# Causal attention kernel on eight cores: queries left unnormalised until the exponentials, a third query tile summed by DVE

## The chip, the cores and the metric

One Trainium2 chip with its eight cores. All run the same program, each on its own four of the 32 sequences, with a copy of all weights. The time is device microseconds of the slowest core. A core has five engines with queues of their own, which run in order: TensorE (PE, its weight loads shown as PEld), VectorE (DVE), ScalarE (ACT), GpSimd (POOL), and SyncE (SP), which issues the transfers. They meet through semaphores.

## The reference

For each sequence of 256 tokens with 256 features the network adds four parts to x: a cross attention, two layers of a local attention with a feed-forward part, a convolved attention and a gated feed-forward part, each behind a layer norm. The change lies in the two layers. Cut to what matters:

```python
h = shift_token(x); q, k, v = split(h @ wqkv)        # 8 heads of 64
q = l2norm(q) * q_scale                               # t / clip(norm(t), 1e-12) per token and head
k = l2norm(k) * k_scale
q, k = rotary_xpos(q, k)          # t*cos*s + rotate_half(t)*sin*s  (k: /s)
sim = (q * 8) @ k.T               # window of 128: own and previous block, causal
o = softmax(masked sim) @ v
x = x + o @ wo                    # then shift, layer norm, gelu feed-forward, add
```

The factor 1/norm of a query is one number per token and head. It multiplies a whole row of sim, so it can be applied before the scores or inside the exponential.

## The kernel before, in words

A core works in two steps of two sequences (s = 0, 1), and in each step on four tiles of 128 tokens (t = 0 to 3, NT = 4). In a step the stages are cross attention, layer 0, layer 1, convolved attention, gated part. The change touches the front of each layer, so it occurs four times in a run. The order of every engine is written out by hand; every hand-over is a wait on a semaphore count.

The front of a layer has two parts. I call the first the rotation, the second the attention.

**Rotation.** TensorE projects queries, keys and values tile by tile (`tokens_of`, L576 and L579) into banks of PSUM. r counts the eight query and key tiles: r = 2t is the query of tile t, r = 2t + 1 its key.
- ACT: `squares(r)` squares the bank into `sq` (L1324), `norms(r)` takes the root of the head sums (L1332); between them it copies values (L1340) and turned tiles (`turn_qk`, L1312 and L1315). Its list is squares 0, 1, norms 0, features, squares 2, norms 1, squares 3, values 0, norms 2, squares 4, norms 3, turned tile 0, squares 5, norms 4, values 1, squares 6, norms 5, turned tile 1, squares 7, norms 6, values 2, norms 7, the table for Exp, turned tile 2, values 3.
- DVE: in iteration r it sums the squares of r + 2 by heads into `ss` (L1899), then for r + 1 takes the reciprocal (L1905), scales the bank by it into `qn` (L1910) and multiplies that by the cosines into `qa` (L1915). In iterations 5, 6 and 7 it also does the softmax input of the first three groups (`local_softmax`, L1889).
- POOL: for each r it multiplies the half-swapped `qn` by the sines into `qb` (L2251) and adds `qb` to `qa` (L2255). For the two r in LATE, the query and key of the last tile, DVE does the sum instead (L1923).
- TensorE turns `qa` (L831), ACT copies it to QT2 and KT2.

`qn` and `qb` have two halves, one for queries and one for keys, so tile t + 1 can be written when tile t has been read; `qa` has four. In the program's view the three are pieces of two larger buffers, so the profile shows `qn`, `qb` and `sq` as h_cols and `qa` as o_cols, and the score and probability tiles as e_cols.

**Attention.** There are twelve groups of scores (two for an even tile with four heads of 128 columns, four for an odd one with two heads of 256). For group u TensorE computes scores (L934); DVE adds the mask and takes the minimum into `mx`, since the cosine and sine tables of queries carry a minus sign (L1889); ACT takes `exp(mx - score)` head by head (L1258); TensorE turns the four blocks (L956), ACT copies them (L1264), TensorE multiplies by the values (L972), DVE divides by the sums (L1779, L1781). Between groups ACT casts five pieces of the weights of the feed-forward part (L1233), and after each POOL forms its low part by a subtraction (L2205).

POOL's two-operand instructions elsewhere (L2205, L2269) and DVE's small products (L1687) serve below only as rows.

Of the kernel before, what the change touches and what calls it, by code (L numbers as in the profile page):

```python
# [55 lines left out]
LATE = (2*NT-2,2*NT-1)  # L56
# [36 lines left out]
def bass_cross_local_conv_mix_kernel(nc, a, out):  # L93

    with ExitStack() as ctx:
# [156 lines left out]
        mx = sb("mx", [P, ER, 4])  # L252
        mx1 = sb("mx1", [P, E1R, 4])
# [105 lines left out]
        def bank_of(key):  # L359
            return bank[place[now[0], key][0]]  # L360
# [53 lines left out]
        e2_ready, p2_ready, pt2_ready = signal("e2_ready", DEPTH * len(LOCAL)), signal("p2_ready", DEPTH * len(LOCAL)), signal("pt2_ready", DEPTH * len(LOCAL))  # L414
# [14 lines left out]
        qn_ready, qa_ready = signal("qn_ready", DEPTH * NT * 2), signal("qa_ready", DEPTH * NT * 2)  # L429
# [58 lines left out]
        def _(pe):  # L488
# [13 lines left out]
            for s in range(UNROLL):  # L502
# [310 lines left out]
                for l in L:  # L813
# [20 lines left out]
                    def tokens_of(i, t):  # L834
                        reader = (v2_ready, l * NT + t) if i == 2 else (qn_ready, l * 2 * NT + 2 * t + i)
                        qkv_tokens((("q2", "k2", "v2")[i], l, t), reader, i * INNER)
# [85 lines left out]
                    def local_scores(n):  # L922
# [6 lines left out]
                        for i, h in enumerate(heads):  # L929
                            for par in range(2):  # L930
                                key = ("s2", l, n + par)
                                b = take(key, (e2_ready, l * len(LOCAL) + n + par)) if i == 0 else bank_of(key)
# [272 lines left out]
        def _(act):  # L1205
# [5 lines left out]
            for s in range(UNROLL):  # L1211
# [92 lines left out]
                for l in L:  # L1304
# [12 lines left out]
                    def squares(n):  # L1317
# [3 lines left out]
                        act.wait_ge(full_of(key), full_at(key, it))  # L1321
                        if t >= 1:
                            act.wait_ge(ss_sum, due(ss_sum, it, l * 2 * NT + n - 2))
                        f(sq[:, i, :], bank_of(key)[:, :], ACT.Square).then_inc(sq_ready, 1)  # L1324

                    def norms(n):
# [3 lines left out]
                        if t >= 1:  # L1330
                            act.wait_ge(qn_ready, due(qn_ready, it, l * 2 * NT + n - 2))
# [42 lines left out]
                    for u in range(len(LOCAL) + 1):  # L1374
                        if u < len(LOCAL):
                            heads = len(local_groups(LOCAL[u][0])[0][1])
                            exponentials(u, l * len(LOCAL) + u, heads, 512 // heads, e2_ready, p2_ready, sign=-1.0)
# [172 lines left out]
        def _(dve):  # L1550
# [27 lines left out]
            for s in range(UNROLL):  # L1578
# [300 lines left out]
                for l in L:  # L1879
                    def local_softmax(u):  # L1880
# [9 lines left out]
                        last.then_inc(e2_ready, 1)  # L1890

# [3 lines left out]
                    for r in range(-2, 2 * NT):  # L1895
# [4 lines left out]
                        if 0 <= r + 1 < 2 * NT:  # L1900
                            t, i = divmod(r + 1, 2)
                            b = bank_of((("q2", "k2")[i], l, t))
                            dve.wait_ge(full_of((("q2", "k2")[i], l, t)), full_at((("q2", "k2")[i], l, t), it))
                            dve.wait_ge(nrm_ready, due(nrm_ready, it, base + r + 1))
                            v.reciprocal(rr[:, i, :], rr[:, i, :]).then_inc(rr_ready, 1)  # L1905
                            dve.wait_ge(rr_ready, own(rr_ready, it))
                            q4 = qn[:, i, :].rearrange("p (h d) -> p h d", h=H2)
                            if r + 1 >= 2:
                                dve.wait_ge(qb_ready, due(qb_ready, it, base + r - 1))
                            stt(q4, wide(rr[:, i, :], [P, H2, HD2], 2), 1e12, b[:, :].rearrange("p (h d) -> p h d", h=H2), ALU.min, ALU.mult).then_inc(qn_ready, 1)  # L1910
                            dve.wait_ge(qn_ready, own(qn_ready, it))
                            if t >= 2:
                                dve.wait_ge(full_of((("qT", "kT")[i], l, t - 2)), full_at((("qT", "kT")[i], l, t - 2), it))
                            q3 = qa[:, (r + 1) % 4, :].rearrange("p (h d) -> p h d", h=H2)
                            tt(q3, q4, wide(rotl[:, l, t % 2, 2 * i, :], [P, H2, HD2], 1), ALU.mult).then_inc(qa_ready, 1)  # L1915
# [258 lines left out]
        def _(pool):  # L2174
            g = nc.gpsimd
            g.memset(half[:], -0.5)
            g.memset(one[:], 1.0).then_inc(half_set, 1)
# [8 lines left out]
            for s in range(UNROLL):  # L2186
# [310 lines left out]
```

## Time and profile before

| | |
|---|---|
| two runs | 802.83 and 824.05 us, median 813.44 |
| profiled execution | 800.14 us |
| its span, first to last instruction of a core | 780.3 to 798.4 us (core 3 slowest) |
| busy on core 3 | PE 723.9 us (91%), DVE 541.8 (68%), ACT 441.2 (55%), POOL 418.9 (52%) |

The span leaves out what lies before the first and after the last instruction (1.7 us). Busy shares are means over stages with different limits; a busy PE is not a PE at its peak, and an instruction that waits inside its engine counts as busy.

### The profile page before, as it was taken

The page shows a single profiled execution, that of the slowest core. Times are in us where ns is not written, and L with a number is a line of the kernel's source. Part 1 is how long each engine was busy: PE and PEld are TensorE (multiplying, and loading weights), DVE is VectorE, ACT ScalarE, POOL GpSimd, SP SyncE. Part 2 cuts the span into 40 slices and gives each one's busy share as a digit, 9 for nine tenths or more (in the row PEclk, how much of TensorE's full clock was granted, in tenths as well). Part 3 has the DMA queues.
Part 4 walks back from the last instruction along what each step waited for, and adds up shares of the span by engine and source line. Part 5 has one row for each costly group of instructions (what it writes and reads, how often), then busy time and mean ns, then how long its engine had stood idle before and what let it go on. Part 6 is the DMA issues. An engine that isn't in the chain of part 4 may idle for free.

```text
span 798.4 us, 14887 instructions; the slowest of 8 cores (780.3 to 798.4 us)
## 1 busy us (share of the span) xinstructions
PE 723.9 (91%) x5242; PEld 607.4 (76%) x5242; DVE 541.8 (68%) x1653; ACT 441.2 (55%) x993; POOL 418.9 (52%) x459
## 2 busy tenths in 40 slices
PE   5889999978889986999999897999889999999986
PEld 5567798766778866888787576798769988888855
DVE  4788756558756764677667979565775667766745
ACT  1454774235764443666564645955477454676662
POOL 5765652437632644676532939526665237766610
PEclk8888888879999989999999999999999999999979
DMA  8910202012202058775300000100300214775300
GB/s 168 296 39 1 80 1 80 1 48 91 80 2 75 1 127 221 182 153 123 82 15 1 28 1 19 62 2 1 138 2 2 55 59 115 187 159 115 76 1 26
DMA packets 68258, 58.16 MB, mean 73 GB/s; under 512 B 6344, under 2 KB 65112, under 8 KB 68184
## 3 DMA queue, kind: packets, MB, share of 16 engines
q1 hardware_dynamic: 68184, 57.21, 27.8%
q8 instruction: 42, 0.69, 0.3%
q14 instruction: 32, 0.26, 0.1%
HBM read 49.59 MB, written 7.61 MB: 72 GB/s over the span
## 4 chain that ended last, share of the span: by engine, by line
PE 27%; DVE 13%; issue 7%; ACT 5%; POOL 2%; POOLq 0%; DVEq 0%; ACTq 0%
PE bank L1115 9%; PE bank L1128 2%; ACT e_cols L1258 2%; PE bank L561 1%; PE bank L972 1%; DVE h_cols L1910 1%; PE bank L592 1%; PE bank L1091 1%; DVE ss L1899 1%; PE bank L1052 1%; PE bank L1119 1%; PE bank L872 1%; DVE mx L1787 1%; PE bank L718 1%; POOL h_parts L2269 1%
## 5 line engine op out<-in xcount | busy, mean ns | idle before, releaser
L1115 PE MATMUL bank<-qk_cols,o_cols 128*128 128x129 f32 x1024 | 130.3, 280 | 5.1 <-DVE mx L2101 3.6
L1115 PEld LDWEIGHTS bank<-qk_cols,o_cols 128*128 128x128 f32 x1024 | 121.5, 194 | 10.5 <-issue 5.0
L2287 POOL TENSOR_TENSOR o_cols<-h_cols 128x256 f32<-128x256 f32 x128 | 77.4, 625 | 85.5 <-PE bank L1119 65.4
L1258 ACT ACTIVATE e_cols<-e_cols,mx 128x256 f32<-128x256 f32 (+1 forms) x256 | 107.9, 480 | 11.6 <-DVE mx L1889 10.3
L1264 ACT COPY e_cols<-bank 128x512 f32<-128x512 f32 (+1 forms) x144 | 83.4, 579 | 47.1 <-PE bank L1128 17.4
L2093 DVE TENSOR_TENSOR e_cols<-bank,third 128x512 f32<-128x512 f32 x64 | 44.2, 690 | 48.4 <-ACT third L1487 48.4
L2269 POOL TENSOR_TENSOR h_parts<-h_cols,o_parts 128x256 fp32r<-128x256 f32 x48 | 35.6, 752 | 71.4 <-ACT o_parts L1410 71.3
L2251 POOL TENSOR_TENSOR h_cols<-h_cols,rotl 128x512 f32<-128x512 f32 x32 | 55.8, 1745 | 30.9 <-DVE h_cols L1910 30.9
L480 POOL TENSOR_TENSOR o_cols<-h_cols 128x512 f32<-128x512 f32 x62 | 71.2, 1148 | 0.0
L2192 POOL TENSOR_TENSOR rstd<-rstd,half 128x2 f32<-128x2 f32 x20 | 14.0, 702 | 86.6 <-DVE rstd L1721 86.6
L2205 POOL TENSOR_TENSOR low_w<-raw_w,high_w 128x1408 fp32r<-128x1408 f32 (+1 forms) x16 | 40.3, 2519 | 32.8 <-ACT high_w L1233 32.8
L1486 ACT COPY third<-bank 128x256 f32<-128x256 f32 x64 | 23.9, 373 | 56.7 <-PE bank L1115 56.0
L2054 DVE TENSOR_TENSOR h_cols<-bank,keepT 128x512 f32<-128x512 f32 x64 | 44.0, 690 | 14.2 <-PE bank L1052 9.0
L972 PEld LDWEIGHTS bank<-V,e_cols 128*128 128x128 f32 x384 | 48.6, 199 | 4.7 <-issue 3.2
L972 PE MATMUL bank<-V,e_cols 128*128 128x65 f32 x384 | 51.8, 282 | 0.0
L1404 ACT ACTIVATE h_cols<-bank,w_b 128x256 f32<-128x256 f32 (+1 forms) x48 | 22.7, 474 | 50.3 <-PE bank L595 49.8
L592 PE MATMUL bank<-F_high,low_w 128*128 128x256 f32 x176 | 48.6, 298 | 0.3 <-DVE xin L1587 0.3
L2101 DVE CUSTOM_DVE_ANT_0 e_cols<-e_cols,bank 128x256 f32<-128x256 f32 x128 | 48.6, 416 | 0.0
L592 PE MATMUL bank<-F_high,high_w 128*128 128x256 f32 x176 | 46.9, 287 | 0.0
L1983 DVE SCALAR_TENSOR_TENSOR h_cols<-bank,w_b,h_cols 128x256 f32<-128x256 f32 (+1 forms) x48 | 22.5, 478 | 31.9 <-ACT h_cols L1404 31.8
L576 PE MATMUL bank<-high_qkv,F_high 128*128 128x512 f32 x96 | 41.3, 430 | 0.0
L1128 PE MATMUL bank<-w_ident,e_cols 128*128 128x128 f32 x256 | 39.3, 276 | 1.6 <-ACT e_cols L1264 1.6
(294 smaller groups left out, 1928.5 us busy)
## 6 DMA issues: line engine op xcount, KB each, us to landing
qk_cols<-tap_rows SPq DMA_DIRECT2D x64, 260.0 KB, 3.6
raw_qkv<-in_L_ffn_wqkv SPq DMA_DIRECT2D x4, 1536.0 KB, 7.3
raw_w<-in_w1p SPq DMA_DIRECT2D x4, 1408.0 KB, 11.6
key_parts<-qk_parts SPq DMA_DIRECT2D x16, 256.0 KB, 3.9
qk_parts<-query_parts SPq DMA_DIRECT2D x26, 128.0 KB, 2.8
qk_parts<-key_parts SPq DMA_DIRECT2D x26, 128.0 KB, 3.3
raw_w<-in_w2p SPq DMA_DIRECT2D x4, 768.0 KB, 12.9
raw_wo<-in_L_ffn_wo SPq DMA_DIRECT2D x4, 512.0 KB, 7.4
```

Of the source, the lines that this page charges most:

```text
L480: return op(S4[:, u % DR, 0:4:3].rearrange("p e j q -> p j q e"), kept[:, :, 0:T].rearrange("p j (q e) -> p j q e", e=2), kept[:, :, 2:T + ...
L592: mm(out, w["w1"][:, k, cols], F_high[:, k, bb, 1:T + 1], start=k == 0 and w is LOW, stop=False)
L972: last = mm(zs[h // 4][:, (h % 4) * (HD2 + 1):(h % 4 + 1) * (HD2 + 1)], PT[:, (u - 1) % PR, blk * P:(blk + 1) * P], V2[:, kt, h, :], start ...
L1115: last = mm(b[:, lo:lo + P + 1], S4[:, (u + 1) % DR, n, jt, :], band[:, (u + 1) % BR, n, jt:jt + P + 1][:, ::-1], start=j == 0 and jt == 0 ...
L1128: last = tp(b[:, (jt * 2 + i2) * P:(jt * 2 + i2 + 1) * P], E[:, (u - 1) % ER, i2 * T + jt * P:i2 * T + (jt + 1) * P], ident[:])
L1258: last = f(e, e, ACT.Exp, bias=mx[:, u % ER, g:g + 1], scale=sign)
L1264: copy(PT[0:rows, u % PR, :], bank_of(key)[0:rows, :]).then_inc(probs_turned, 1)
L2054: tt(S0[:, n % SR, :, 1:T + 1], b[:, :].rearrange("p (j i) -> p j i", j=2), keepT[:], ALU.mult).then_inc(s0_ready, 1)
L2093: tt(e, wide(bank_of(("c3m", n))[:, 0:T], [P, 2, T], 1), third[:], ALU.add).then_inc(pq_ready, 1)
L2101: last = v.tensor_tensor_reduce(e[:, i, :], e[:, i, :], bank_of(("c3o", n))[:, i * T:(i + 1) * T], 1.0, HUGE, ALU.add, ALU.min, mx[:, n % ...
L2251: g.tensor_tensor(b4, q4, wide(sines, [P, H2, 2, HD2 // 2], 1), ALU.mult).then_inc(qb_ready, 1)
L2287: last = g.tensor_tensor(S4[:, u % DR, n], after, middle, op)
```

## The change

- Queries are no longer normalised before the rotation. ACT copies the query's bank into the query half of `qn` ahead of its square, and POOL takes its sine product from there. DVE's cosine product for a query reads the bank itself; the scaling of the bank (L1910) remains for keys alone.
- The query's factor, min(1/norm, 1e12) times -1, goes into `rq`, 128x8, one small DVE instruction for a tile.
- The minima of a group are multiplied by `rq` into `bias`, one small DVE instruction for a group. The exponentials read `rq` as ACT's scale operand, and `bias`.
- LATE has a third entry, r = 4, the query of tile 2: its sum is DVE's.
- Signals follow: ACT's copy of a query waits until POOL's sine product of the query before has been made; a query's bank is free after DVE's cosine product.

The diff, cut to its core:

```diff
-LATE = (2*NT-2,2*NT-1)
+LATE = (2 * NT - 4, 2 * NT - 2, 2 * NT - 1)
+        bias = sb("bias", [P, ER, 4])
+        minus = sb("minus", [P, H2])
+        rq = sb("rq", [P, NT, H2])
...
+                def local_exponentials(l, u):
+                    t, g = LOCAL[u]
+                    heads = local_groups(t)[g][1]
+                    width = 512 // len(heads)
+                    act.wait_ge(e2_ready, due(e2_ready, it, 2 * (l * len(LOCAL) + u) + 1))
+                    for i, h in enumerate(heads):
+                        e = E[:, u % ER, i * width:(i + 1) * width]
+                        last = f(e, e, ACT.Exp, bias=bias[:, u % ER, i:i + 1], scale=rq[:, t, h:h + 1])
+                    last.then_inc(p2_ready, 1)
...   (ACT, squares)
+                        if i == 0:
+                            if t >= 1:
+                                act.wait_ge(qb_ready, due(qb_ready, it, l * 2 * NT + n - 2))
+                            copy(qn[:, 0, :], bank_of(key)[:, :]).then_inc(qc_ready, 1)
...   (DVE, local_softmax)
+                        if g == 0:
+                            dve.wait_ge(rq_ready, due(rq_ready, it, l * NT + t))
+                        dve.wait_ge(e2_ready, due(e2_ready, it, 2 * (l * len(LOCAL) + u)))
+                        n = len(heads)
+                        stt(bias[:, u % ER, 0:n], mx[:, u % ER, 0:n], -1.0, rq[:, t, heads[0]:heads[-1] + 1:2], ALU.mult, ALU.mult).then_inc(e2_ready, 1)
...   (DVE, rotation)
+                            if i == 0:
+                                if t >= 2:
+                                    dve.wait_ge(full_of(("qT", l, t - 2)), full_at(("qT", l, t - 2), it))
+                                tt(q3, b, wide(rotl[:, l, t % 2, 0, :], [P, H2, HD2], 1), ALU.mult).then_inc(qa_ready, 1)
+                                dve.wait_ge(nrm_ready, due(nrm_ready, it, base + r + 1))
+                                v.reciprocal(rr[:, 0, :], rr[:, 0, :]).then_inc(rr_ready, 1)
+                                dve.wait_ge(rr_ready, own(rr_ready, it))
+                                stt(rq[:, t, :], rr[:, 0, :], 1e12, minus[:], ALU.min, ALU.mult).then_inc(rq_ready, 1)
+                            else:
...   (keys as before)
...   (POOL)
-                        pool.wait_ge(qn_ready, due(qn_ready, it, l * 2 * NT + r))
+                        source = (qc_ready, kn_ready)[i]
+                        pool.wait_ge(source, due(source, it, l * NT + t))
```

## Rows read from the trace of the kernel before

**Rows 1.** Table of cores: span and mean granted TensorE clock, the slowest core.
```profile
core 3: 798.4 us, clock 0.941
```
**Rows 2.** Single lines, whole run: count, ns min/median/max, first and last start.
```profile
L2251 POOL TENSOR_TENSOR h_cols<-h_cols,rotl x32: 1717/1739/1807, 69.0 to 587.6; 128x512 f32<-128x512 f32 x32
L1910 DVE SCALAR_TENSOR_TENSOR h_cols<-rr,bank x32: 686/687/689, 68.3 to 586.8; 128x512 f32<-128x512 f32 x32
L1905 DVE RECIPROCAL rr<-rr x32: 180/188/203, 68.0 to 586.6; 128x8 f32<-128x8 f32 x32
L1899 DVE TENSOR_REDUCE ss<-h_cols x32: 668/674/687, 66.9 to 582.7; 128x8 f32<-128x512 f32 x32
L1246 ACT ACTIVATE F_high<-bank,w_b,w_g x16: 556/563/570, 126.2 to 635.0; 128x256 fp32r<-128x256 f32 x16
L1404 ACT ACTIVATE h_cols<-bank,w_b x48: 457/475/477, 131.2 to 645.5; 128x256 f32<-128x256 f32 x40, 42x256 f32<-42x256 f32 x8
```
**Rows 3.** Busy time by stretch, third occurrence; behind PE to POOL granted clock, DMA.
```profile
470.00:500.00 30.00, 25.31 (x140) 19.63 (x139) 28.44 (x66) 15.16 (x38) 22.07 (x15) 1.00 0.10 28
499.00:515.00 16.00, 14.69 (x124) 12.29 (x123) 9.34 (x59) 15.34 (x33) 8.71 (x3) 1.00 0.18 77
```
**Rows 4.** POOL in order of time: start, duration, instruction, idle time ahead and releaser.
```profile
475.58 1.81 POOL L2251 TENSOR_TENSOR h_cols<-h_cols,rotl 128x512 f32<-128x512 f32 x1 [2.87 <-DVE h_cols L1910]
...
478.72 1.73 POOL L2251 TENSOR_TENSOR h_cols<-h_cols,rotl 128x512 f32<-128x512 f32 x1
480.53 1.26 POOL L2255 TENSOR_TENSOR o_cols<-o_cols,h_cols 128x512 f32<-128x512 f32 x1
481.75 1.74 POOL L2251 TENSOR_TENSOR h_cols<-h_cols,rotl 128x512 f32<-128x512 f32 x1
...
484.81 1.75 POOL L2251 TENSOR_TENSOR h_cols<-h_cols,rotl 128x512 f32<-128x512 f32 x1
...
490.93 1.74 POOL L2251 TENSOR_TENSOR h_cols<-h_cols,rotl 128x512 f32<-128x512 f32 x1
...
496.38 1.72 POOL L2251 TENSOR_TENSOR h_cols<-h_cols,rotl 128x512 f32<-128x512 f32 x1 [0.67 <-DVE h_cols L1910]
...
507.11 3.18 POOL L2205 TENSOR_TENSOR low_w<-raw_w,high_w 128x1408 fp32r<-128x1408 f32 x1 [1.40 <-ACT high_w L1233]
```
**Rows 5.** DVE in order of time, third occurrence.
```profile
480.78 1.56 DVE L1915 TENSOR_TENSOR o_cols<-h_cols,rotl 128x512 f32<-128x512 f32 x1
...
496.28 0.69 DVE L1915 TENSOR_TENSOR o_cols<-h_cols,rotl 128x512 f32<-128x512 f32 x1
...
498.58 0.28 DVE L1889 CUSTOM_DVE_ANT_0 e_cols<-bank,w_causal 128x128 f32<-128x128 f32 x1
...
507.73 0.08 DVE L1889 DVE_READ_ACCUMULATOR2_ANT mx<- 128x1 f32 x1
```
**Rows 6.** ACT in order of time, third occurrence.
```profile
479.68 0.60 ACT L1324 ACTIVATE h_cols<-bank 128x512 f32<-128x512 f32 x1 [0.69 <-PE bank L579]
...
499.54 1.28 ACT L1258 ACTIVATE e_cols<-e_cols,mx 128x128 f32<-128x128 f32 x4 [1.63 <-DVE mx L1889]
...
507.96 0.56 ACT L1264 COPY e_cols<-bank 128x512 f32<-128x512 f32 x1
508.43 0.91 ACT L1258 ACTIVATE e_cols<-e_cols,mx 128x256 f32<-128x256 f32 x2
...
529.69 1.02 ACT L1246 ACTIVATE F_high<-bank,w_b,w_g 128x256 fp32r<-128x256 f32 x2 [0.24 <-PE bank L544]
```
**Rows 7.** The chain of waits, late in that attention: start, us, what.
```profile
525.66 1.79 PE bank L972 x16
```
**Rows 8.** A small DVE product beside POOL (two POOL instructions in a row), and alone.
```profile
276.89 1.46 POOL L2269 TENSOR_TENSOR h_parts<-h_cols,o_parts 128x256 fp32r<-128x256 f32 x2
277.65 0.86 DVE L1687 TENSOR_TENSOR qk_cols<-qk_cols,km 4x144 f32<-4x144 f32 x1
282.01 0.29 DVE L1696 TENSOR_TENSOR qk_cols<-qk_cols,km 4x144 f32<-4x144 f32 x1
```

More of the change, by code:

```diff
@@ L428, in bass_cross_local_conv_mix_kernel @@
         rr_ready = signal("rr_ready", DEPTH * NT * 2)
-        qn_ready, qa_ready = signal("qn_ready", DEPTH * NT * 2), signal("qa_ready", DEPTH * NT * 2)
+        qc_ready, kn_ready, rq_ready = (signal(n, DEPTH * NT) for n in ("qc_ready", "kn_ready", "rq_ready"))
+        qa_ready = signal("qa_ready", DEPTH * NT * 2)
         qb_ready = signal("qb_ready", DEPTH * NT * 2)
@@ L931, in local_scores @@
                                 key = ("s2", l, n + par)
-                                b = take(key, (e2_ready, l * len(LOCAL) + n + par)) if i == 0 else bank_of(key)
+                                b = take(key, (e2_ready, 2 * (l * len(LOCAL) + n + par))) if i == 0 else bank_of(key)
                                 rows = slice(HD2 * par, HD2 * par + HD2)
@@ L1330, in norms @@
                         if t >= 1:
-                            act.wait_ge(qn_ready, due(qn_ready, it, l * 2 * NT + n - 2))
+                            done = (rq_ready, kn_ready)[i]
+                            act.wait_ge(done, due(done, it, l * NT + t - 1))
                         f(rr[:, i, :], ss[:, i, :], ACT.Sqrt).then_inc(nrm_ready, 1)
@@ L1375, in _ @@
                         if u < len(LOCAL):
-                            heads = len(local_groups(LOCAL[u][0])[0][1])
-                            exponentials(u, l * len(LOCAL) + u, heads, 512 // heads, e2_ready, p2_ready, sign=-1.0)
+                            local_exponentials(l, u)
                         if u >= 1:
@@ L1906, in _ @@
[L1906 to L1911, printed above, removed]
@@ L1912, in _ @@
-                            if t >= 2:
-                                dve.wait_ge(full_of((("qT", "kT")[i], l, t - 2)), full_at((("qT", "kT")[i], l, t - 2), it))
-                            q3 = qa[:, (r + 1) % 4, :].rearrange("p (h d) -> p h d", h=H2)
-                            tt(q3, q4, wide(rotl[:, l, t % 2, 2 * i, :], [P, H2, HD2], 1), ALU.mult).then_inc(qa_ready, 1)
+                            q3 = qa[:, (r + 1) % 4, :].rearrange("p (h d) -> p h d", h=H2)
+                            if i == 0:
[7 more added lines that the diff above has]
+                            else:
+                                dve.wait_ge(nrm_ready, due(nrm_ready, it, base + r + 1))
+                                v.reciprocal(rr[:, 1, :], rr[:, 1, :]).then_inc(rr_ready, 1)
+                                dve.wait_ge(rr_ready, own(rr_ready, it))
+                                k4 = qn[:, 1, :].rearrange("p (h d) -> p h d", h=H2)
+                                if t >= 1:
+                                    dve.wait_ge(qb_ready, due(qb_ready, it, base + r - 1))
+                                stt(k4, wide(rr[:, 1, :], [P, H2, HD2], 2), 1e12, b, ALU.min, ALU.mult).then_inc(kn_ready, 1)
+                                dve.wait_ge(kn_ready, own(kn_ready, it))
+                                if t >= 2:
+                                    dve.wait_ge(full_of(("kT", l, t - 2)), full_at(("kT", l, t - 2), it))
+                                tt(q3, k4, wide(rotl[:, l, t % 2, 2, :], [P, H2, HD2], 1), ALU.mult).then_inc(qa_ready, 1)
@@ L2176, in _ @@
             g.memset(half[:], -0.5)
+            g.memset(minus[:], -1.0)
             g.memset(one[:], 1.0).then_inc(half_set, 1)
```

9 lines of the change are left out of this document (4 added, 5 removed).

## The prediction

> **What bounds the kernel now.** I read the table of cores first: the slowest takes 798.4 us, with a mean granted clock of 0.941 of the full 2.4 GHz [rows 1]. The program is the same on all eight, so a delay in the order of work reaches every one. The change touches one stage that occurs four times: two steps by two layers, 32 of POOL's sine products in all, 1717 to 1807 ns each, the first at 69.0 us and the last at 587.6 [rows 2]. The third, 470 to 515 us, is the one I cost, and I multiply by four. In its first 30 us TensorE is busy 25.3 us, DVE 28.4, ACT 15.2 and POOL 22.1; in the 16 us from 499 ACT is busy 15.3 and TensorE 14.7; the granted clock is 1.00, the 2.4 GHz level, in both [rows 3].
>
> The first part is the rotation. Its POOL queue is what to see [rows 4]: sine product (1.74 us), sum (1.28 us), sine product, with no gap, eight tiles in a period of about 3.03 us; the only hole is 0.67 us ahead of the last. I call the products M0 to M7 and the sums A0 to A5 (even: query of tile 0 to 3, odd: key). POOL sets this pace. DVE looks as busy, but a part of that is waiting: its cosine product takes 0.69 us when it starts with POOL's instruction and 1.56 us when it starts 0.25 us after one; it then ends 0.55 us after POOL's does (482.34 and 481.79) [rows 4, 5]. An instruction of DVE with one operand in PSUM takes 0.69 us whatever POOL does (686 to 689 ns in 32) [rows 2]. So two SBUF operands on DVE wait for a running POOL instruction.
>
> The second part is the attention proper. ACT runs back to back there: exponentials, copies of turned tiles, casts of weights [rows 6]. It starts late for one reason: the second group's exponentials stand 1.63 us for DVE, which is behind the last POOL product [rows 5, 6]. From some 515 us on TensorE is the bound, the chain of waits going through its matmuls (1.79 us for 16 of them, say) [rows 7], so a delay up to there goes straight to the end.
>
> **The change part by part, for one layer.** No DMA is moved, and TensorE's list is the same.
>
> *Head start.* The query copy runs on ACT when the bank is full, where POOL now stands 2.87 us for DVE, until 475.58 [rows 4]. But A0 still needs DVE's product, and M1 the normalised key, which on DVE stays behind the same head sums and one 0.69 us product. Today POOL gets to M1 about 0.3 us after the key is there, since A0 comes between; that much can go: minus 0.35, from zero to the whole 2.87 if nothing stopped POOL there [rows 4].
>
> *The copy's wait.* The query half of the copy buffer is single: ACT's copy of tile t waits until POOL's product of tile t-1 has read it. For tile 1 that is long done. For tile 2 the copy, now free to be taken near 479.7 (where the square is [rows 6]), waits for the end of M2, some 483.2. Queued behind it on ACT are its own square, the next square root and copies of turned tiles; on DVE the head sum of tile 2 stands ahead of the scaling of key 1, and M3 waits for that. From the end of M2: copy 0.47 (a copy of that size is 0.56, less the overlap of 0.09 that back-to-back rows show), square 0.60, head sum 0.59 (0.67 less overlap), reciprocal 0.19, scaling 0.69, 0.15 for five hand-overs (an estimate; POOL's sum starts 0.08 after the product that it waits for): 2.7 us [rows 2, 4, 6]. Now M3 starts 1.32 us after M2 ends, A2 being all that lies between [rows 4]. Cost: 1.4.
>
> *The third query sum on DVE.* A4 leaves POOL (1.28 us). But the copy of tile 3 waits for M4, and by the same loop M5 starts 2.7 us after M4 ends, where now it is 1.3: POOL has nothing to do in the time that was freed. Cost again 1.4, and the removal earns nothing. On DVE the sum (0.69 alone) meets M5 and ends 0.55 after it.
>
> *The small products.* The query factor (128x8) and each group's bias (128x4) are DVE instructions with two SBUF operands. Is a small one held as a large one is? The nearest row is a 4x144 product: 0.86 us beside a POOL instruction, 0.29 alone [rows 8]. I take it that it is. At the end of the loop DVE does, from the start of M5: the sum, until 0.55 past M5's end (2.3), head sum and query product (1.3), reciprocal (0.1), factor, held by M6 (on POOL from 3.0 on, M5 and A5 ahead of it) until 4.8, softmax group 0.94 (498.58 to 499.54 now, with the start of its exponentials), its bias 0.2 (a 128x8 reciprocal is 0.19 [rows 2]), reciprocal and scaling 0.9: M7 at 6.8 against 5.45 now [rows 4]. Cost 1.35; without the hold 0.35 [rows 2, 4, 5, 6]. The bias of the second group puts 0.2 more ahead of its exponentials. Together the second exponentials start 4.0 us later (minus 0.35, 1.4, 1.4, 1.35, 0.2); 2.9 if small ones are not held.
>
> The 16 copies themselves (9.0 us of ACT) lie in ACT's idle half; the 16 scalings saved (0.69 each) lie on DVE, which does not set the pace. Both count nothing but through the waits above.
>
> *The scale operand.* An exponential now reads a scale per partition besides its bias. A pair of ACT instructions with both takes 1.02 us against 0.91 for a pair of exponentials of the same size with a bias alone: 0.05 each; single durations of 563 against 475 ns give 0.09 [rows 2, 6]. From the second group to the eighth 20 exponentials run on an ACT without slack: 1.0 to 1.8 us, and I take 1.0, since spacing, not duration, counts on a full engine. The Trainium skill, "ScalarE: Activation LUTs", section "What ACT_TABLE_LOAD costs", has about 93 ns for each pointer operand; by that this term would be 1.9 us, and the total some 3.5 us more.
>
> *The biases in the attention.* When ACT ends a cast of weights, POOL starts a subtraction of 3.18 us, and ACT goes on to exponentials [rows 4, 6]. Counting groups from 0, DVE is through with groups 4 and 5 at 507.81 [rows 5], so with two biases of 0.2 the one for group 5 would be issued at about 508.0, under the subtraction of 507.11 to 510.29, and ACT wants it at 508.43 [rows 6]. As the rows stand ACT loses 1.9; were the instruction caught at the start of the subtraction, 3.2. I take 2.6; nothing if small ones are not held. The other four subtractions meet biases that ACT needs later, or TensorE's stretch.
>
> Sum for a layer: 4.0 + 1.0 + 2.6 = 7.6 us; by four 30.4. The profiled execution took 800.14 us: 830.5, say 831. It is 0.3% below the quicker of the two runs shown (802.83); the other was 824.05, and their median 813.44 is the mean of one of each.
>
> **Rivals.**
> *Small products pass beside POOL.* Then 2.9 + 1.0 to 1.8, near 4.0 to 4.9 a layer: 816 to 820. For it: the only small row is a single instruction [rows 8]. Against: it is a clear one, three times its length.
> *The head start holds (faster).* If ACT's copies were never late, POOL would start M0 2.9 us sooner, lose 1.28 with A4 and the hole of 0.67: 4.9 a layer, 780.6 in all. It decides at the copy of tile 2: taken before M2 ends, the gain stands; after it, it is gone. The wait is written in the code, and M2 cannot start before A1 ends, so little speaks for it.
> *POOL is held as well.* M1, M3, M5 and M7 are each released together with a two-operand product of DVE. If POOL then waited for DVE as DVE waits for POOL, each would lose the 0.55 us that such a product needs once it has its operands: 2.2 a layer, 8.8 in all, 839. Against: M7 starts 0.10 us after such a product and takes 1.72 us all the same [rows 4, 5]. The Trainium skill, "SBUF — State Buffer", section "Who interferes with whom", has it that whichever is issued first holds the shared pair of ports for its whole instruction and the other blocks fully; of this the trace agrees with DVE's side and does not show POOL's.
> *The loop's loss is taken up.* If the loop still ends where it does now, since POOL has one sum less (1.28 per layer against one late copy of 1.4) and the second copy is no later than the first, only operands and small products remain, 1 to 2 us a layer: 804 to 808, no change that counts.
> *The clock falls.* TensorE's waits for the turned keys grow with each late product. The row of this stage holds 1.00 with TensorE busy 25.3 of 30 us [rows 3]. If a stretch at the 1.2 GHz level followed each loop, of the 14.7 us of matmuls in the next 16 a quarter to a third would be done twice as slowly, 3.7 to 4.9 us a layer: 845 to 850.
>
> **How the numbers follow.** Forecast (826 to 836) 0.42; POOL held as well (836 to 843) 0.10; small ones pass 0.22; taken up 0.14; head start 0.06; clock 0.06. Less than about 2% a measurement of this kernel cannot tell from no change; on 800.14 that is 816. Slower: 0.42 + 0.10 + 0.20 + 0.06 = 0.78 (a tenth of the 0.22 falls under 816); within 2%: 0.14 + 0.02 = 0.16; faster: 0.06. For 8 in 10 the range reaches from the middle of the taken-up case, 806, to the clock case, 850.
>
> **What would show it.** In the changed profile: ACT's query copies of tiles 2 and 3 with idle time of about 4 us ahead of them, released by POOL's product; POOL idle 1.4 us ahead of M3 and 2.7 ahead of M5; DVE idle over 3 us ahead of the head sums of tiles 2 and 3; bias products of 0.2 us, and some of 1 to 3 us where POOL runs; exponentials 50 to 90 ns longer; ACT waiting for a bias in mid attention. It is wrong if POOL's line stays without gaps, if the bias products never grow, or if the stages lengthen by less than 3 us each.

## The result, and the profile after

Eleven runs of the changed kernel have a median of 855.64 us (841.29 to 901.77), ten of the kernel before 806.45. Ten of those eleven fell in a disturbed state, in which the cores of one die, or of both, run longer at a lower clock; medians here and below count such runs, ratios leave them out. The ratio is 1.0553, 95% interval 1.043 to 1.0675. The profiled execution took 838.1 us, 38 more than that of before, and a later set of four (the ninth run below) gives 841.49 beside 797.41, ratio 1.0574, interval 1.0522 to 1.0626. Slower, as forecast, but by 38 to 44 us and not 31.

I read the changed kernel on its slowest core, third occurrence of the rotation and attention, and measure both profiles from the start of M1, POOL's first key product. Table of cores:

```profile
core 7: 836.0 us, clock 0.924
```

POOL in order of time (start, duration, instruction, idle time ahead and what ended it):

```profile
489.25 1.26 POOL L2287 TENSOR_TENSOR h_cols<-h_cols,rotl 128x512 f32<-128x512 f32 x1
...
495.73 1.80 POOL L2287 TENSOR_TENSOR h_cols<-h_cols,rotl 128x512 f32<-128x512 f32 x1 [1.49 <-DVE h_cols L1945]
...
498.83 1.29 POOL L2287 TENSOR_TENSOR h_cols<-h_cols,rotl 128x512 f32<-128x512 f32 x1
...
502.92 1.78 POOL L2287 TENSOR_TENSOR h_cols<-h_cols,rotl 128x512 f32<-128x512 f32 x1 [1.44 <-DVE h_cols L1945]
...
505.99 1.27 POOL L2287 TENSOR_TENSOR h_cols<-h_cols,rotl 128x512 f32<-128x512 f32 x1
510.13 1.72 POOL L2287 TENSOR_TENSOR h_cols<-h_cols,rotl 128x512 f32<-128x512 f32 x1 [2.86 <-DVE h_cols L1945]
...
516.92 1.73 POOL L2287 TENSOR_TENSOR h_cols<-h_cols,rotl 128x512 f32<-128x512 f32 x1 [2.15 <-DVE h_cols L1945]
...
528.57 3.16 POOL L2240 TENSOR_TENSOR low_w<-raw_w,high_w 128x1408 fp32r<-128x1408 f32 x1 [1.77 <-ACT high_w L1237]
534.68 3.17 POOL L2240 TENSOR_TENSOR low_w<-raw_w,high_w 128x1408 fp32r<-128x1408 f32 x1 [2.96 <-ACT high_w L1237]
```

These are M0 to M5 and M7, then two subtractions. The queue whose only gap was 0.67 us ahead of M7 [rows 4] now has gaps ahead of M1, M3, M5 and M7; M0 starts 6.5 us ahead of M1 instead of 3.1, and it helps nothing. And the query products take 1.26 to 1.29 us where every product took 1.72 to 1.81. That I had not foreseen.

ACT in the same stretch, the copies of tiles 2 and 3 first:

```profile
500.20 0.59 ACT L1340 COPY h_cols<-bank 128x512 f32<-128x512 f32 x1 [3.71 <-POOL h_cols L2287]
...
507.36 0.59 ACT L1340 COPY h_cols<-bank 128x512 f32<-128x512 f32 x1 [3.93 <-POOL h_cols L2287]
...
520.27 1.65 ACT L1273 ACTIVATE e_cols<-e_cols,bias,rq 128x128 f32<-128x128 f32 x4 [2.49 <-DVE bias L1915]
...
531.78 1.09 ACT L1273 ACTIVATE e_cols<-e_cols,bias,rq 128x256 f32<-128x256 f32 x2 [1.59 <-DVE bias L1915]
...
537.91 1.65 ACT L1273 ACTIVATE e_cols<-e_cols,bias,rq 128x128 f32<-128x128 f32 x4 [1.28 <-DVE bias L1915]
```

Four exponentials take 1.65 us against 1.28 [rows 6], and ACT, which ran without a break here, now stands idle ahead of groups 5 and 7 (counted from 0). DVE shows why. The bias products of 128x2 and 128x4 take 0.16 us when POOL is idle; these two end with POOL's subtractions of 528.57 and 534.68 (531.75 and 531.73; 537.87 and 537.85):

```profile
513.73 1.07 DVE L1937 SCALAR_TENSOR_TENSOR rq<-rr,minus 128x8 f32<-128x8 f32 x1
...
529.33 2.42 DVE L1915 SCALAR_TENSOR_TENSOR bias<-mx,rq 128x2 f32<-128x2 f32 x1
...
532.70 0.16 DVE L1915 SCALAR_TENSOR_TENSOR bias<-mx,rq 128x4 f32<-128x4 f32 x1
...
535.14 2.73 DVE L1915 SCALAR_TENSOR_TENSOR bias<-mx,rq 128x4 f32<-128x4 f32 x1
```

TensorE waits in its turn (1.67 and 1.91 us ahead of turned blocks), and then something happens that [rows 3] don't show. Its matmuls, the products with the values as example:

```profile
533.02 0.63 PE L960 MATMUL bank<-w_ident,e_cols 128*128 128x128 f32 x4 [1.67 <-ACT e_cols L1273]
...
534.64 1.11 PE L976 MATMUL bank<-V,e_cols 128*128 128x65 f32 x8
...
542.73 1.97 PE L976 MATMUL bank<-V,e_cols 128*128 128x65 f32 x8
...
555.30 1.95 PE L976 MATMUL bank<-V,e_cols 128*128 128x65 f32 x16
```

Eight of them take 1.11 us, then 1.97, and at the end 1.95 for sixteen, the first pace again. The same by stretches of 6 us (busy time of PE, PEld, DVE, ACT, POOL, then the granted clock):

```profile
528.00:534.00 6.00, 4.12 (x40) 3.59 (x38) 5.52 (x23) 4.27 (x8) 3.16 (x1) 1.00 0.01 3
534.00:540.00 6.00, 3.53 (x30) 2.96 (x27) 5.75 (x23) 4.72 (x12) 3.17 (x1) 0.88 0.00 0
540.00:546.00 6.00, 6.00 (x28) 4.85 (x27) 0.95 (x5) 3.63 (x8) 1.83 (x1) 0.50 0.00 1
546.00:552.00 6.00, 6.00 (x43) 6.00 (x43) 5.15 (x18) 3.54 (x7) 1.71 (x1) 0.77 0.00 0
```

TensorE was busy 4.1 and 3.5 of 6 us, then its granted clock fell to 0.50, the 1.2 GHz level, for some 10 us (0.12, 0.50 and 0.23 of three stretches of 6, over 0.50). Before, it was at 1.00 through this layer ([rows 3] up to 515 us). It does not fall everywhere: on cores 1 and 2 of the same execution the same biases are held and TensorE is as busy, but the clock stays at 1.00. Core 2:

```profile
517.00:523.00 6.00, 4.12 (x38) 3.59 (x38) 5.52 (x21) 4.26 (x8) 3.16 (x1) 1.00 0.01 3
523.00:529.00 6.00, 3.53 (x30) 2.96 (x28) 5.75 (x23) 4.72 (x12) 3.17 (x1) 1.00 0.00 0
529.00:535.00 6.00, 6.00 (x54) 5.46 (x53) 3.55 (x17) 5.50 (x11) 1.84 (x2) 1.00 0.00 1
```

From M1 to the end of the last product with the values the layer took 48.72 us before (478.72 [rows 4] to the end of what starts at 525.66 [rows 7]) and takes 61.52 now; M1 itself comes 0.45 later after POOL's last instruction ahead of it. Over the eight cores the mean is 11.0, 7.6, 11.9 and 12.6 us more in the four layers, 43 in all; the spans of the same two executions differ by 37 in the mean, so the stretches between the layers lose nothing and give 6 back. The loss lies in the four layers.

### The profile page after: what moved, and what is told of

The parts are those of the page before. It is cut to its first block, busy times and chain, and to the rows that moved or that the text cites. A ratio compares the mean times of both kernels' runs of the same rounds, so it can differ in the third digit from the quotient of the medians.

```text
span 836.0 us, 14940 instructions; the slowest of 8 cores (821.0 to 836.0 us)
## 1 busy us (share of the span) xinstructions
PE 744.9 (89%) x5242; PEld 622.9 (75%) x5242; DVE 564.3 (67%) x1705; ACT 459.3 (55%) x1009; POOL 407.7 (49%) x456
## 4 chain that ended last, share of the span: by engine, by line
PE 27%; DVE 14%; issue 6%; ACT 4%; POOL 3%; POOLq 0%; DVEq 0%; ACTq 0%
PE bank L1119 9%; PE bank L1132 2%; PE bank L976 2%; PE bank L565 1%; DVE bias L1915 1%; PE bank L596 1%; PE bank L1095 1%; PE bank L1056 1%; PE bank L1123 1%; PE bank L960 1%; PE bank L876 1%; DVE mx L1806 1%; DVE o_cols L1957 1%; ACT e_cols L1273 1%; PE bank L722 1%
## 5 line engine op out<-in xcount | busy, mean ns | idle before, releaser
L1273 ACT ACTIVATE e_cols<-e_cols,bias,rq 128x256 f32<-128x256 f32 (+1 forms) x128 | 61.4, 540 | 28.2 <-DVE bias L1915 27.8
L2287 POOL TENSOR_TENSOR h_cols<-h_cols,rotl 128x512 f32<-128x512 f32 x32 | 48.5, 1516 | 49.2 <-DVE h_cols L1945 31.2
L976 PEld LDWEIGHTS bank<-V,e_cols 128*128 128x128 f32 x384 | 56.6, 227 | 6.2 <-issue 3.4
L976 PE MATMUL bank<-V,e_cols 128*128 128x65 f32 x384 | 59.7, 309 | 0.0
L1262 ACT ACTIVATE e_cols<-e_cols,mx 128x256 f32<-128x256 f32 x128 | 58.2, 510 | 0.9 <-DVE mx L2135 0.9
L960 PE MATMUL bank<-w_ident,e_cols 128*128 128x128 f32 x192 | 35.3, 315 | 16.0 <-ACT e_cols L1273 13.3
```

Source lines behind the costliest of these rows:

```text
L976: last = mm(zs[h // 4][:, (h % 4) * (HD2 + 1):(h % 4 + 1) * (HD2 + 1)], PT[:, (u - 1) % PR, blk * P:(blk + 1) * P], V2[:, kt, h, :], start ...
L1262: last = f(e, e, ACT.Exp, bias=mx[:, u % ER, g:g + 1], scale=sign)
L1273: last = f(e, e, ACT.Exp, bias=bias[:, u % ER, i:i + 1], scale=rq[:, t, h:h + 1])
L2287: g.tensor_tensor(b4, q4, wide(sines, [P, H2, 2, HD2 // 2], 1), ALU.mult).then_inc(qb_ready, 1)
```

## The experiments

The theory after the first look: the 13.25 us of the third layer (12.80 and M1's 0.45) are a sum of late copies, scale pointers, held biases and the clock. Each run takes one part away. All are read in the third layer, each on one core, as two stretches: M1 to the start of the second group's exponentials, and from there, as "rest", to the end of the last product with the values. The first stretch agrees within 0.1 us on all eight cores of a run; the rest does not, so its range over the eight stands beside it. Times beside "before" are medians of one set.

| kernel | M1 to second exponentials | rest | rest, eight cores | time | before |
|---|---|---|---|---|---|
| before | 20.82 | 27.90 | 27.90 to 27.92 | | |
| changed (and ninth run) | 24.54 (24.52) | 36.98 (36.90) | 33.02 to 37.92 (33.01 to 38.04) | 841.49 | 797.41 |
| 1 second query buffer | 20.98 | 36.97 | 33.02 to 37.95 | 827.17 | 798.73 |
| 2 no bias products | 24.03 | 29.56 | 29.56 to 29.61 | 812.62 | 798.73 |
| 3 both, rq by constants | 20.48 | 29.58 | 29.56 to 31.15 | 801.50 | 798.73 |
| 4 before, scale pointer | 20.82 | 29.61 | 29.56 to 29.61 | 803.84 | 798.73 |
| 5 two sums on DVE | 23.04 | 33.02 | 33.01 to 37.87 | 868.91 | 813.83 |
| 6 before, three sums | 20.72 | 27.89 | 27.89 to 27.94 | 800.02 | 813.83 |
| 7 divided subtractions | 24.53 | 29.95 | 29.95 to 31.54 | 829.09 | 813.83 |
| 10 buffer and division | 20.96 | 29.94 | 29.94 to 31.53 | 804.99 | 797.41 |
| 11 before, one exponential | 20.32 | 25.92 | 25.92 to 25.93 | 792.99 | 797.41 |
| 12 factor in the mask | 19.78 | 26.29 | 26.28 to 26.30 | 795.18 | 797.41 |

Runs 1 to 4, 5 to 8 and 9 to 12 are three sets, each on a chip of its own. In the second set the kernel before took 812 to 855 us, so of those runs the stretches say more than the medians. Runs 2, 3, 8, 11 and 12 leave the row maximum out of the softmax.

**1. A second buffer for the query copy.**

```diff
-                            if t >= 1:
-                                act.wait_ge(qb_ready, due(qb_ready, it, l * 2 * NT + n - 2))
-                            copy(qn[:, 0, :], bank_of(key)[:, :]).then_inc(qc_ready, 1)
+                            if t >= 2:
+                                act.wait_ge(qb_ready, due(qb_ready, it, l * 2 * NT + n - 4))
+                            copy(qc[:] if t % 2 else qn[:, 0, :], bank_of(key)[:, :]).then_inc(qc_ready, 1)
```

> The changed kernel with a second buffer for the query copy, so that ACT's copy of tile t waits for POOL's product of tile t-2 instead of t-1; all else as changed. Theory (the layer's 11 us are a sum: late copies 2.8, held factor and first biases 1.2, scale pointers 1.85, held biases in the attention 2.9, and some 4 of TensorE's granted clock at 0.50 that follows from its waits in mid attention): the gaps of 2.8 us ahead of M3 and M5 go, the second exponentials start about 3 us sooner, the held biases and the low clock in the attention stay: about 826 beside 838. Rival (the low clock comes from TensorE's waits for late turned keys in the rotation): the granted clock stays at 1.00 through the attention as well and the time is near 810.

827.17 us, ratio 1.0372 (1.0337 to 1.0408). M3 follows without a gap, M5 with one of 0.78, and the second exponentials come 3.56 us sooner. The expected time was 826. The rest of the layer is as long as in the changed kernel, and the clock falls as there (at 0.50 for a while in 27 of the 32 attentions, four on each of eight cores, in both). POOL, then stretches of 6 us:

```profile
496.46 1.74 POOL L2289 TENSOR_TENSOR h_cols<-h_cols,rotl 128x512 f32<-128x512 f32 x1
...
501.58 1.74 POOL L2289 TENSOR_TENSOR h_cols<-h_cols,rotl 128x512 f32<-128x512 f32 x1 [0.78 <-DVE h_cols L1946]
```
```profile
524.00:530.00 6.00, 4.21 (x32) 3.44 (x32) 5.46 (x18) 4.72 (x10) 3.16 (x1) 1.00 0.01 3
530.00:536.00 6.00, 4.84 (x21) 3.72 (x22) 2.29 (x13) 4.67 (x10) 1.83 (x1) 0.50 0.00 1
```

So the low clock of the attention does not come from the rotation's waits.

**2. No bias products.**

```diff
-                        last.then_inc(e2_ready, 1)
...
-                        stt(bias[:, u % ER, 0:n], mx[:, u % ER, 0:n], -1.0, rq[:, t, heads[0]:heads[-1] + 1:2], ALU.mult, ALU.mult).then_inc(e2_ready, 1)
+                        last.then_inc(e2_ready, 2)
```

> The changed kernel without the bias products: the exponentials take a constant zero as bias, so the row maximum is left out of the softmax (numerator and denominator change by the same factor). The loop and the scale pointers stay. Theory: the 3.2 us of bias products on the path go, TensorE loses its two waits of 1.7 and 1.9 us in mid attention, and the clock stays at 1.00 there: 838 - 4 x (3.2 + 4.2), about 808. Rival (low clock from the rotation's waits): only the products go, 838 - 13, about 825, with 0.50 rows left in each attention.

812.62 us, ratio 1.0211 (1.0160 to 1.0261), above the expected 808 and far from the rival's 825. The rest of the layer is 29.56 us, 7.4 less than changed. The clock holds through all 32 attentions; what is left of the fall is a short one in the rotation, where the late copies still are:

```profile
490.00:496.00 6.00, 4.00 (x21) 3.14 (x20) 4.63 (x8) 3.08 (x8) 4.49 (x4) 1.00 0.00 0
496.00:502.00 6.00, 5.91 (x32) 4.58 (x31) 3.81 (x6) 3.43 (x8) 3.06 (x3) 0.72 0.01 3
...
520.00:526.00 6.00, 4.91 (x39) 4.04 (x38) 2.70 (x16) 6.00 (x14) 4.08 (x2) 1.00 0.00 0
```

That one costs nothing that can be read here: the changed kernel has it in 17 of its 32 rotations, and M1 to the second exponentials takes 24.50 to 24.58 us with it and without.

**3. Both, and the factor from two constants** (`ts(rq, rr, 1e12, -1.0, ALU.min, ALU.mult)` in place of the product with a tile of -1).

> The changed kernel with the second query buffer, without the bias products (zero as bias, the row maximum left out), and with the factor rq made by two constants, so that it has one SBUF operand. What stays of the change is the copy, the pointer scale, the third sum. Theory: nothing is held, no gaps, clock at 1.00: the scale pointers cost 1.85 us a layer on the path and POOL's query products are 0.45 us shorter than before, so 790 to 802 beside 800 for the kernel before. Rival (ACT's copies themselves or TensorE set the pace of the loop): it ends no sooner than before and the time is 807 or more.

801.50 us, ratio 1.0018 (0.9995 to 1.0042): the upper end of the expected 790 to 802. What is left over 27.90 is 1.68, the pointers (core 0; on core 7 alone the clock fell for 3.4 us, and the rest took 31.15). One hope failed: the factor, with a single SBUF operand, is held all the same (0.17 us when no POOL instruction had started before it, else 1.05 to 1.20). All 16 (shortest, median, longest in ns):

```profile
L1932 DVE TENSOR_SCALAR rq<-rr x16: 171/1123/1198, 69.9 to 582.0; 128x8 f32<-128x8 f32 x16
```

**4. The scale pointer alone, in the kernel before.**

```diff
-                            exponentials(u, l * len(LOCAL) + u, heads, 512 // heads, e2_ready, p2_ready, sign=-1.0)
+                            exponentials(u, l * len(LOCAL) + u, heads, 512 // heads, e2_ready, p2_ready, sign=minus[:])
```

> The kernel before, with one edit: the local exponentials read their constant scale of -1 from a 128x1 tile instead of taking it as an immediate. Nothing else changes, nothing can be held. Theory (0.0925 us more for each exponential, 20 of them on a full ACT in each layer): +1.85 us a layer, +7.4 in all. Rival, as I forecast (spacing 0.05): +4 in all. If ACT were not the bound there: 0.

803.84 us, ratio 1.0078 (1.0055 to 1.0101). In the stretch that it can touch the third layer is 1.71 us longer on the slowest core, 1.66 to 1.68 on the others. ACT, in order of time:

```profile
499.93 1.66 ACT L1259 ACTIVATE e_cols<-e_cols,mx,minus 128x128 f32<-128x128 f32 x4 [1.26 <-DVE mx L1890]
...
503.86 1.10 ACT L1259 ACTIVATE e_cols<-e_cols,mx,minus 128x256 f32<-128x256 f32 x2
```

Against 1.28 for four and 0.91 for two [rows 6] that is 0.095 each, on the full engine 1.71/20 = 0.086. In this layer that is near the theory's 1.85 and not my 1.0. The total, 5.1 us more, lies between the 7.4 and the 4, since the second layer loses only 0.55 at full clock (its rest takes 35.17 us, 34.62 before).

**5. The third sum undone.**

```diff
-LATE = (2 * NT - 4, 2 * NT - 2, 2 * NT - 1)
+LATE = (2*NT-2,2*NT-1)
```

> The changed kernel with LATE as it was (two sums on DVE, the third query sum back on POOL); all else as changed. Theory: M5 waits 2.87 us for the late copy, so A4 (1.28) fits in there and costs nothing, while DVE is rid of a sum of 1.75 us between M5's start and the factor of the last query: M7 and the second exponentials 1.1 to 1.7 us sooner in each layer, 4 to 7 us in all beside 838. Rival (as I forecast, the third sum neither earns nor costs anything beside the copy's wait): no change, 838.

In this layer 1.50 us sooner to the second exponentials, within the theory's 1.1 to 1.7, and the third sum is a loss in the changed kernel. The total says less: 836.27 us was the quickest run, where 831 to 834 was expected, and the ratio, 1.0288 (1.0243 to 1.0333), is to a slower kernel before than in the other sets. More is to be had from the rest of the layer. The same biases are held here as in the changed kernel (ACT waits 1.60, 1.28 and 0.52 us), yet on the core read, core 0, the clock stays at 1.00, as on cores 1 and 2 of the changed kernel.

That parts two terms. The rest is 33.02 here, and 33.04 and 33.02 on those two cores: 3.4 over 27.90 + 1.7 is the held biases alone, and the 3.96 up to the 36.98 of core 7 is the clock alone (3.6 to 4.9 on the six cores on which it fell).

**6. The third sum alone, in the kernel before** (the same line, the other way).

> The kernel before with the third query sum on DVE as its only change. Theory: POOL is rid of 1.28 us a layer, but DVE's sum meets M5 and is held for some 1.75 us, and M7 waits for DVE (0.67 us before already): what POOL gains DVE loses, within 1 us a layer, so within 4 us of the kernel before. Rival (POOL alone sets the loop's pace): 1.28 us sooner in each layer, 5 us in all.

20.72 + 27.89 against 20.82 + 27.90: a tenth of a microsecond in the layer, as the theory has it. The ratio of the totals is 0.9853 (0.9753 to 0.9953), some 12 us less; as the layer is as long as before, I read no gain of the edit from it.

**7. The subtractions divided.**

```diff
-                    g.tensor_tensor(LOW[name][:, rows, cols], RAW[name][:, rows, cols], HIGH[name][:, rows, cols].bitcast(F32), ALU.subtract).then_inc(done, 1)
+                    for rows, cols in parts:
+                        last = g.tensor_tensor(LOW[name][:, rows, cols], RAW[name][:, rows, cols], HIGH[name][:, rows, cols].bitcast(F32), ALU.subtract)
+                    last.then_inc(done, 1)
```

> The changed kernel with each of POOL's weight subtractions in the attention cut into 3 or 4 instructions of about 0.8 us or less; the same result. Theory (a bias product waits for the POOL instruction that runs, not for the work behind it): bias products of at most 0.9 us instead of 2.4 and 2.7, ACT's waits for them nearly gone, TensorE's two waits in mid attention shorter, the clock at 1.00 there: some 5 to 6.5 us a layer, 812 to 818 beside 838. Rival 1 (POOL keeps DVE out through all its pieces in a row): no change, 838. Rival 2 (the low clock in the attention comes from the rotation): only the waits go, about 828.

Each subtraction is now 4 instructions of 352 columns, or one for each row of 256. The rest falls from 36.98 to 29.95 us, 7.0 where 5 to 6.5 were expected, and the long falls of the clock go with it: 11 of the 32 attentions still have one, of 3.4 us, all eight second layers among them. The biases on this core (shortest, median, longest in ns), and POOL:

```profile
L1915 DVE SCALAR_TENSOR_TENSOR bias<-mx,rq x48: 160/163/832, 93.6 to 634.2; 128x2 f32<-128x2 f32 x32, 128x4 f32<-128x4 f32 x16
```
```profile
522.28 3.61 POOL L2246 TENSOR_TENSOR low_w<-raw_w,high_w 128x352 fp32r<-128x352 f32 x4 [1.34 <-ACT high_w L1237]
```

DVE gets in between two of POOL's instructions that stand in a row, so a bias waits for the one that runs: 0.83 us at most instead of 2.73 in this layer. 829.09 us, ratio 1.0194 (1.0164 to 1.0223). By itself that time is the second rival's 828 and not the theory's 812 to 818; but the kernel before took 813.83 in this set and not 799, and the rest of the layer and its clock are what the theory said. The tenth run shows it again in another set.

**8 and 12. The factor in the mask instruction.** DVE multiplies the scores by rq and adds the mask in one step, from PSUM; one exponential of 128x512 for a group.

```diff
-                            last = v.tensor_tensor_reduce(E[:, u % ER, cols], b[:, cols], mask, 1.0, HUGE, ALU.add, ALU.min, mx[:, u % ER, i:i + 1])
+                            last = stt(E[:, u % ER, cols], b[:, cols], rq[:, t, h:h + 1], mask, ALU.mult, ALU.add)
...
-                        last = f(e, e, ACT.Exp, bias=bias[:, u % ER, i:i + 1], scale=rq[:, t, h:h + 1])
+                    f(E[:, u % ER, :], E[:, u % ER, :], ACT.Exp, scale=-1.0).then_inc(p2_ready, 1)
```

> The changed kernel with the second query buffer and the query's factor moved once more: DVE's mask instruction multiplies the scores by it (a scalar operand; one operand in PSUM) while it adds the mask; the exponentials have neither a pointer scale nor a bias and are one instruction of 128x512 for a group; the row maximum is left out of the softmax; the norm's lower limit sits in the root (1e-24 under it) and the factor is the bare reciprocal. Theory (nothing held, no pointers, ACT's group spacing falls from 1.18 or 0.81 to some 0.5): 1.7 us a layer from the pointers and 1.5 to 3 from the single exponential beside the 801.5 of the third run: 783 to 789, under the kernel before. Rival (TensorE or DVE takes over as the bound of the attention): only the pointers' part, 794 to 797.

> The kernel of the eighth run again (second query buffer, factor in the mask instruction, one exponential for a group, row maximum left out), in one set with the eleventh. In its profile three layers of four are 2.6 us shorter than before from the start of M1, and the second layer is 7 us longer with the clock at 0.50 there. Theory: the same again, 790 to 794 where the kernel before takes 799. Rival (the fall in the second layer was an accident): 783 to 787.

800.58 us the first time, ratio 0.9811 (0.9619 to 1.0002), and 795.18 in the other set, ratio 0.9972 (0.9951 to 0.9993). The three layers are 2.6 us shorter than before, the second is longer again (61 to 68 us from M1, 56 to 58 before), with the clock at 0.50 for 10 us and more: neither expectation of the total held, that of the layer did.

**9. The changed kernel again.**

> The changed kernel itself, beside the three others of this set. In the profiled execution its layers are 8.9 us longer than before from the start of M1 on where the clock stays at 1.00 (4 of 32) and 12 to 14 us where it falls to 0.50. Theory (the fall is a part of the change's price and not an accident of one run): again 4.5 to 5.5% over the kernel before, 835 to 842 where that takes 799. Rival (an accident): 9.3 x 4 = 37 is the whole, and without the falls near 830 to 836.

841.49 us, the theory, though at 5.7% a little over its 4.5 to 5.5. The "4 of 32" in the expectation was a miscount: outside the second layer three of 24 took 57.5 us from M1 in the first profile, the others 60.9 to 62.7.

**10. Both repairs.**

> The changed kernel with the second query buffer and the divided weight subtractions together; the same result as the reference. Theory (the parts add up): from the last POOL instruction ahead of the rotation to the last product with the values 68.67 - 3.56 - 7.05 = 58.1 us in the third layer, 2.6 more than before (1.7 of it the scale pointers), 808 to 811 where the kernel before takes 799. Rival (the parts overlap: either fix alone already rids the attention of its low clock): 60 or more in that layer, 817 and up.

From the last POOL instruction ahead of the rotation 58.05 us in the third layer of core 3 (20.96 + 29.94 and 7.15 up to M1): the parts add up to a tenth. 804.99 us, ratio 1.0093 (1.0068 to 1.0119), below the expected 808 to 811. This is the change as it computes, with its two stalls mended, and it is still slower than before, by 7.6 us, of which the pointers are some 5.6 (1.7 in each of three layers, 0.55 in the second).

**11. One exponential in the kernel before.**

```diff
-                            exponentials(u, l * len(LOCAL) + u, heads, 512 // heads, e2_ready, p2_ready, sign=-1.0)
+                            f(E[:, u % ER, :], E[:, u % ER, :], ACT.Exp, scale=-1.0).then_inc(p2_ready, 1)
```

> The kernel before with nothing of the change; its mask is added by one DVE instruction for a group and the exponentials are one instruction of 128x512 with a constant scale of -1 and no bias: the row maximum is left out of the softmax. It shows whether what the eighth run gained belongs to the change or to the single exponential. Theory (to the exponential): its layers are at least 1.6 us shorter than before, 792 or less where that takes 799. Rival (TensorE's stretch behind the exponentials is the bound, the gain was the loop's): 797 to 799.

792.99 us, ratio 0.9949 (0.9924 to 0.9974), the fastest median of all and a microsecond over the expected 792. ACT takes half as long for a group as it did [rows 6]:

```profile
501.80 0.63 ACT L1377 ACTIVATE e_cols<-e_cols 128x512 f32<-128x512 f32 x1 [1.80 <-DVE e_cols L1888]
```

Its layers, the second apart, are 2.5 us shorter than before (46.25 from M1). So what runs 8 and 12 gained does not need the change: it comes with the single exponential, the single mask instruction and the missing row maximum, which no run parts. In the second layer this kernel too takes 60.2 to 67.0 us from M1, and the clock falls there though it has no bias product to hold.

## Why the prediction missed

The direction was right, and so was the loop of late copies; the time was not: 831 forecast, 806 to 850 the range, 855.64 measured, 838.1 in the profiled execution, 841.49 in the ninth run. Point by point, in the third layer:

- *Head start*: -0.35 forecast, +0.45 measured. M1 waits for the scaling of its key, which stands on DVE behind the head sum of tile 1's query, and that waits for ACT's square, now with a copy (0.48 from start to start) ahead of it. I had taken that chain as unchanged. (In the fourth layer M1 comes 0.81 sooner instead.)
- *The copy's wait*: 2.7 us from M2's end to M3 forecast, 2.80 measured (500.12 to 502.92). *The third query sum*: 2.7 from M4's end to M5, 2.87 measured; POOL's freed time earned nothing. *The small products at the end*: M5 to M7 6.8 forecast, 6.79 measured. Second exponentials: 4.0 later, 4.17 measured, and that is luck: the head start was off by 0.80, and from M1 on the loop lost 3.72 and not 4.35, as two of the query products between M1 and M7 became 0.45 shorter each. Run 1 shows that the single buffer makes 3.56 of it; run 3 beside run 1 gives 0.50 to the bias products and the factor; and with both gone the second exponentials start 0.34 sooner after M1 than before.
- *The scale operand*: 1.0 forecast of 1.0 to 1.8, 1.71 measured (run 4). I argued that spacing counts, and took the spacing from another instruction with another source. The Trainium skill, "ScalarE: Activation LUTs", section "What ACT_TABLE_LOAD costs", gives about 93 ns for a pointer operand; the rows agree with 92 to 95.
- *The biases in the attention*: 2.6 forecast, 3.4 measured (run 5 at the full clock). The one for group 5 came as described (2.42 us held); group 7's, 2.73, I had put among those that ACT needs later. Before, DVE was through with group 7 at 510.91, ahead of the subtraction of 511.15; now its bias starts 0.46 behind the one of 534.68. The engines had become late by different amounts, so the meetings of before could not be carried over.
- *The clock falls*: this is the step that failed. It stood as a rival with 0.06, and as nothing in the sum, on the ground that the rotation's row held 1.00 with TensorE busy 25.3 of 30 us. I looked for it behind late keys, in the rotation; there it came too, and cost nothing (run 2). What cost time came in the attention, where biases that I had forecast myself are held, and on top of the forecast's sum: 3.96 us in the third layer, where the rival had 3.7 to 4.9. That the price fits is luck, since the reason that I gave for it was another. Runs 2, 7 and 10, in which no bias is held long, keep 1.00 in the attention or lose 1.6 us or less in this layer; run 1, which mends only the rotation, loses it as the changed kernel does. The trace of before held a warning that I had not read: on cores 1 and 7 the clock fell in the attention of the second layer, for 3.4 us, and its rest took 36.2 us instead of 34.6. Core 1:

```profile
228.00:234.00 6.00, 5.51 (x35) 5.40 (x35) 1.63 (x8) 2.11 (x5) 1.81 (x1) 0.72 0.02 4
```

- *Times four*: the second layer, whose rest took 34.6 us already, lost 7.6 and not 11 to 13. Four times the third layer would have been 53 us, not the 43 measured.

Without the clock the sum of the third layer is 9.3 (0.45 + 3.72 + 1.7 + 3.4) and not 7.6; with it 13.25.

*POOL held as well*: I said that M7's 1.72 us spoke against it. But M7 was held too, as every product of before (the last section shows it), so it costs nothing new and the query products even lose their wait. The signs that I listed came, but DVE's idle time ahead of the head sums was 2.43 and 2.42 us, not over 3.

What is shown by taking a part away: copies, pointers, held biases, and that in this kernel the low clock of the attention goes with the biases (27 of 32 attentions have it with them, none without, run 2). They are not its only occasion, as the second layers of runs 11 and 12 show. Open is why it stays away with the same waits on cores 1 and 2 of the changed kernel.

## What to carry to other kernels

An instruction of 0.16 us that is held by a long one on another engine can cost nearly the length of that one (2.73 of 3.17 us here). Cutting the long one helped (run 7); giving the short one an SBUF operand less did not (run 3). When a change adds waits to a stage in which TensorE is the bound, price its lower clock as a term of the forecast, in the place where the waits fall. A single buffer between two engines turns a head start into a chain.

## What the runs showed of the hardware that was not expected

- **POOL's products of before contained a wait.** With a DVE product of two SBUF operands under way at their start, all 256 of before and 128 of the changed kernel, they take 1.71 to 1.81 us; the other 128 of the changed kernel take 1.25 to 1.29. In the twelfth run it is seen on keys of one layer: M3 starts while DVE has none running, M5 just behind one (POOL, then DVE):

```profile
486.63 1.28 POOL L2282 TENSOR_TENSOR h_cols<-h_cols,rotl 128x512 f32<-128x512 f32 x1
...
491.40 1.74 POOL L2282 TENSOR_TENSOR h_cols<-h_cols,rotl 128x512 f32<-128x512 f32 x1 [0.90 <-DVE h_cols L1939]
```
```profile
487.09 0.68 DVE L1929 TENSOR_TENSOR o_cols<-bank,rotl 128x512 f32<-128x512 f32 x1
...
491.31 0.69 DVE L1943 TENSOR_TENSOR o_cols<-h_cols,rotl 128x512 f32<-128x512 f32 x1
```

  The Trainium skill, "SBUF — State Buffer", section "Who interferes with whom", says that whoever issues first holds the shared pair; the rows now agree on POOL's side as well, by 0.45 us. A duration that is the same in every row, 1.74 here, can still hold a wait: POOL's sums of the same shape took 1.26 to 1.41 us in that kernel.
- **One SBUF operand is enough to be held** if the instruction is a TENSOR_SCALAR (1.05 to 1.20 us beside POOL, 0.17 otherwise, run 3), while a reciprocal of the same 128x8 takes 0.18 to 0.21 throughout. The same section of the Trainium skill names that instruction among those that can take the pair.
- **The granted clock fell to 0.50 in mid-stage** on core 7, after idle gaps of TensorE of 1.67 and 0.56 us and within one of 1.91. With gaps of 1.68, 0.56 and 1.91 us and the same busy times core 2 of the same execution stayed at 1.00. The rest of the layer took 36.98 us on the one and 33.02 on the other.
